# A reciprocal moved up inside a group, and GpSimd's pair products held until VectorE has copied the state

**Profiler page.** The page is one execution under the profiler, slowest core; times in us unless marked ns, Lnnn a source line. Parts: engine busy times, 40 slices in busy tenths (PEclk is TensorE's granted clock), DMA queues, the critical chain, the costliest instruction groups (busy, mean ns, idle before and its releaser), DMA issues.

```text
span 3441.4 us, 95480 instructions
## 1 busy us (share of the span) xinstructions
PE 3320.2 (96%) x36960; PEld 2501.6 (73%) x36960; DVE 2615.3 (76%) x8088; ACT 2515.3 (73%) x5625; POOL 1542.5 (45%) x1547
## 2 busy tenths in 40 slices
PE   7898888997999999999999999999999999999999
PEld 4555555554788878878888887887888888788887
DVE  4666766667778788788778878878877887887886
ACT  5667776666677777777777777777777777777775
POOL 4444444445444444444444444444444444444443
PEclk9999999999999999999999999999999999999999
DMA  6666676656322222222222222222222222222211
GB/s 159 150 151 137 129 163 146 135 108 146 93 63 63 71 71 63 69 68 66 63 73 68 63 70 70 63 66 71 67 63 73 67 63 68 70 66 66 69 45 43
DMA packets 292068, 294.13 MB, mean 85 GB/s; under 512 B 43072, under 2 KB 223648, under 8 KB 291104
## 3 DMA queue, kind: packets, MB, share of 16 engines
q1 hardware_dynamic: 291616, 288.01, 35.1%
HBM read 104.89 MB, written 58.73 MB: 48 GB/s over the span
## 4 chain that ended last, share of the span: by engine, by line
PE 74%; DVE 1%; ACT 0%; issue 0%; DVEq 0%; ACTq 0%
PE f_ps L1664 19%; PE f_ps L1774 17%; PE f_ps L1786 10%; PE f_ps L1751 6%; PE f_ps L1730 4%; PE f_ps L1691 3%; PE f_ps L1669 3%; PE f_ps L1709 3%; PE f_ps L1740 2%; PE f_ps L1698 2%; PE f_ps L1779 2%; PE f_ps L1713 2%; PE f_ps L1758 1%; PE f_ps L1650 0%; DVE cosine L1365 0%; PE f_ps L1651 0%
## 5 line engine op out<-in xcount | busy, mean ns | idle before, releaser
L1286 POOL TENSOR_TENSOR turned<-qk,rot 128x256 f32<-128x256 f32 x512 | 437.1, 872 | 1258.3 <-ACT qk L1535 1232.9
L1774 PEld LDWEIGHTS f_ps<-hnT,w_s 128*128 128x128 f32 x5120 | 591.7, 192 | 62.6 <-issue 59.8
L1774 PE MATMUL f_ps<-hnT,w_s 128*128 128x128 f32 x5120 | 592.5, 275 | 2.1 <-DVE hnT L1453 2.1
L1397 DVE CUSTOM_DVE_ANT_0 pr<-f_ps,masks_s 128x192 f32<-128x192 f32 x1024 | 323.0, 353 | 346.0 <-PE f_ps L1698 346.0
L1568 ACT ACTIVATE pr<-pr,nmax,rnorm 128x192 f32<-128x192 f32 x1024 | 545.2, 535 | 36.6 <-DVE nmax L1404 36.6
L1414 DVE TENSOR_SCALAR pr<-pr,rsum 128x192 f32<-128x192 f32 x1024 | 441.1, 492 | 9.1
L1664 PE MATMUL f_ps<-wqkv_s,early_s 128*128 128x512 f32 x768 | 351.9, 594 | 3.0 <-ACT qk L1535 1.9
L1786 PE MATMUL f_ps<-w_s,act_u 128*128 128x256 f32 x1536 | 352.7, 379 | 0.0
L1664 PE MATMUL f_ps<-wqkv_s,hT 128*128 128x512 f32 x768 | 350.6, 592 | 0.0
L710 ACT ACTIVATE weights<-t_ps,four_s 128x1024 f32<-128x1024 f32 x320 | 326.6, 1134 | 26.6 <-PE t_ps L864 26.6
L1293 POOL TENSOR_TENSOR rnorm<-ssq,f_mhalf 128x8 f32<-128x8 f32 x128 | 249.7, 1951 | 136.4 <-DVE ssq L1375 136.4
(11 more groups left out here) (176 smaller groups left out, 7048.1 us busy)
## 6 DMA issues: line engine op xcount, KB each, us to landing
qkT<-parts_dram SPq DMA_DIRECT2D x384, 128.0 KB, 6.0
vw<-vw SPq DMA_DIRECT2D x314, 128.0 KB, 2.4
late_s<-late_s SPq DMA_DIRECT2D x314, 128.0 KB, 2.5
parts_dram<-shared SPq DMA_DIRECT2D x64, 384.0 KB, 2.7
kT<-kT SPq DMA_DIRECT2D x62, 256.0 KB, 2.6
late_s<-late_s SPq DMA_DIRECT2D x62, 256.0 KB, 2.7
xnT_dram<-xnT SPq DMA_DIRECT2D x8, 1025.0 KB, 6.0
early_s<-x_dram SPq DMA_DIRECT2D x8, 1024.0 KB, 7.9
```

The costliest lines, as they stand in the source:

```text
L1286: g.tensor_tensor(turned[:, heads, f], qk[:, heads, z], sines, ALU.mult).then_inc(done, 1)
L1397: last = v.tensor_tensor_reduce(out=chances(h), in0=ps[:, SCORES[p], k * 256:k * 256 + BAND], in1=mask_of(it)[:, HALF - k * HALF:HALF - k ...
L1774: last = mm(ps[:, UP[j // 2], o:o + P], w1_s[:, l, c, half * FULL + j * P:half * FULL + j * P + P], hnT[:, c, :], start=(c == 0), stop=(c ...
```

**Starting point.**

| what | before |
|---|---|
| median of three runs | 3442.48 us (3441.48 to 3443.32) |
| the profiled execution, its own time | 3443.23 us |
| its span in the profile | 3441.4 us |
| mean granted TensorE clock | 0.995 |
| TensorE matmul busy | 3320.2 us (96%) |
| VectorE busy | 2615.3 us (76%) |
| ScalarE busy | 2515.3 us (73%) |
| GpSimd busy | 1542.5 us (45%) |
| first and last mask of the first part (L492) start at | 53.0 us and 839.5 us |

**Task.**

```
def taylor_feature_map(x):                 # 16 features -> 1 + 16 + 16 + 120
    x2 = x[..., :, None] * x[..., None, :]
    off = x2[..., IU, JU]                  # the pair products
    diag = jnp.square(x)
    return jnp.concatenate([ones, x / RRD, diag / (RD * R2), off / RD], axis=-1)

xn = layernorm(x)                          # x: 8 x 1024 x 256, 16 heads of 16
q, k = taylor_feature_map(xn @ Wq.T), taylor_feature_map(xn @ Wk.T)
kv = jnp.cumsum(k[..., None, :] * v[..., :, None], axis=2)
y = jnp.einsum('bhtD,bhtdD->bhtd', q, kv)
denom = jnp.sum(q * jnp.cumsum(k, axis=2), axis=-1, keepdims=True) + EPS
y = y / denom
attn = y @ Wo.T
return x + attn + local_transformer(xn)    # 2 layers, the second part
```

**Modification.** GpSimd's `pairs` waits for `state_ready` (VectorE has copied the turned state of the group before) where it waited for `state_ps` (TensorE has summed that state). VectorE inverts the denominators of group 0 inside group 1, ahead of `keep_state`, where it did so at the end of group 1. The denominators of group 1 and 2 are inverted where they were.

```diff
@@ gpsimd, pairs(b, group)
                 if b or group:
-                    pool.wait_ge(state_ps, b * GROUPS + group)
+                    pool.wait_ge(state_ready, b * GROUPS + group)
@@ vector, attention(b, following), for g in range(GROUPS)
                     mask_diagonals(g, 3)
+                    if g == 1:
+                        invert_den(b, 0)
                     keep_state(g)
                     mask_diagonals(g, 4)
                     turn_state(g)
                     add_before(g, 0)
                     if g + 1 < GROUPS:
                         other_rows(g + 1)
-                    if g >= 1:
+                    if g >= 2:
                         invert_den(b, g - 1)
```

**Estimate beforehand.** ScalarE's squares and TensorE's matmuls were taken as the bound within a group. 0.7 - 0.3 + 1.2 + 1.2 = 2.8 us a block, less 0.4, gives 2.4; times 8 is 19 us: 3424 us, range 3415 to 3437 us.

**Effect.** The edit hardly moved the run time (-0.24%).

The changed kernel takes 3431.20 us (median of 6 runs, 3429.98 to 3433.85) against 3441.98 us for the kernel before (6 runs, 3437.62 to 3449.22). The ratio is 0.9976 with a 95% interval of 0.9966 to 0.9986: 0.24% faster, 8 us by the ratio and 10.8 us by the medians. The profiled execution took 3430.89 us, with a span of 3429.1 us, 12.3 us shorter than before.

What follows compares the result with a forecast made beforehand.

Steps and rivals of the forecast that it cites:

- The copy of the state without GpSimd beside it: End of group 0: with GpSimd's products starting later, VectorE's wide mask runs alone; claimed gain 0.7 us a block.
- Its price: Groups 1 and 2: with the products moved onto VectorE's other rows, a late first mask may give back 0.3 us.
- The start of group 3: Twelve loads leave about 2.8 us sooner, so TensorE's wait goes: 1.2 us a block, plus 1.2 us for the clock.
- less 0.4 us for the reciprocal ahead of the state's copy: Group 1: inverting group 0's denominators before the state's copy costs 0.4 us a block, taken off 2.8 us.
- strongest way to the other side: Denominators' read behind group 2's twelve loads: VectorE waits about 1 us; with the clock's dip staying elsewhere, 3450 us.

**Why the prediction was wrong.**

The prediction was 3424 us, from a sum of 19 us under before; the kernel gained 10.8 us by the medians and 8 us by the ratio (0.9976, interval 0.9966 to 0.9986), with 3431.2 us inside the range that was given. The direction was right, the size about twice too large: the gains came as forecast (24.2 us against 24.8 us), the losses were taken at 5.6 us and measured 11.8 us.

**What made the kernel faster.** The main cause is that the twelve loads of group 3 leave the queue earlier, since the write ahead of them waits for an earlier reciprocal. They left 3.4 us behind the state's rows of group 1 and now leave 0.5 us behind them, TensorE no longer waits for them (15.3 us in 9 waits before; after, one wait of 5.3 us at the very first group is left), and the time between the last squares of group 2 and 3 falls from 133.0 to 115.8 us in sum over the eight blocks. In a variant of the changed kernel, with the reciprocal behind the state's copies (ratio 0.9963), these loads alone were held back to about their old place: that sum went back to 135.6 us and the ratio to before rose to 1.0010 (1.0000 to 1.0019).

**The copy of the state without GpSimd beside it: right.** The prediction gave it 0.7 us a block, 5.6 us in all. The time from group 3's last square to that of the next block's group 0, seven intervals, is 4.4 to 7.1 us shorter in the six traces with GpSimd's later start, and 0.3 us shorter in the one with the earlier reciprocal alone. The whole change's first trace has 6.4 us of it and 0.5 us more ahead of block 0. The mask beside it went from 2.84 to 1.22 us. That GpSimd's work moves onto VectorE's small operations was also foreseen: one of them went from 0.39 to 1.10 us. The Trainium skill's page "SBUF — State Buffer", section "SBUF: two separate sides", explains this by one port pair that the two engines take in turn and hold for a whole instruction. The trace before agrees: the mask of 2.84 us began at 582.15 under a product that ended at 583.91, and ended 1.08 us behind it, while GpSimd's next product took 1.62 us where the one after it, of the same size, took 0.64 us.

**Its price: right in the whole change, wrong by itself.** The prediction subtracted 0.3 us a block for late masks. With GpSimd's later start alone, the reciprocal in its old place, the time between group 1 and 2 was 116.3 us (116.5 us before), so late masks cost next to nothing there. But alone the later start made the kernel slower, 1.0037 (1.0025 to 1.0049). The reciprocal stands there behind the small operations that the products slow down, so group 3's loads left 1.5 us later, TensorE waited 2.62 us for them instead of 1.22 us in the block looked at, and the time between group 2 and 3 rose to 150.0 us. The prediction added the parts up as if they did not depend on each other. The earlier reciprocal alone gave 1.0007 (0.9997 to 1.0017). Neither part shows a gain alone, and together they gain 0.24%.

**The start of group 3: right in total, not in its split.** The prediction had 1.2 us for the wait and 1.2 us for the clock in every block, 19.2 us in all; the measured gain is 17.2 us. Before, the clock fell to its lower level of 1.2 GHz at this place in three of the eight blocks only. There the interval was 17.5 to 19.8 us, in four others 15.6 to 16.0 us and in one 14.9 us, against 14.5 us now. So the wait alone was worth some 1.4 us a block (15.9 against 14.5 us) and the lower clock another 1.6 us in two blocks; in the first block a wait of 2.5 us and the lower clock cost 5.3 us together. That is about 6 us for the clock, where the prediction had 9.6 us, and 11 us for the wait.

**The step that failed: the losses, "less 0.4 us for the reciprocal ahead of the state's copy", with nothing for the earlier loads.** With the 0.3 us for the masks the prediction had 0.7 us a block, 5.6 us, on the loss side. The measured loss is 11.8 us, in two places; in a second trace of the changed kernel it is 14.7 us (13.7 and 1.0 us).

- *Group 1 to 2, 7.2 us.* The prediction took the earlier departure of group 3's loads to be free. It is not: for some ten microseconds they keep the DMA engines full, for seven or more of these no 16 KB instruction packet moves, and TensorE then stands still in some blocks with no engine to wait for. That TensorE ran out of instructions is inferred from this. Such gaps were there before too, 5.5 us in all between group 0 and 1, but none between group 1 and 2; now three there make 4.3 us. With the loads early the time between group 1 and 2 was 123.5 to 136.6 us in five traces; with the loads late it was 115.8 to 116.5 us in three, among them the kernel in which only the start of the loads, and of the queue behind them, was changed: 123.5 us with them free, 115.8 us with them held.
- *Group 0 to 1, 4.6 us (1.0 us in the second trace).* The cause of this part is not shown. Two things stand there. TensorE's own gaps rose from 5.5 to 9.1 us. And the prediction named a danger, a reciprocal that waits for a read behind twelve loads, as its strongest way to the other side, at "about 1 us", outside the sum. The wait came in 7 of 8 blocks, 9.7 us in total, up to 2.4 us. The read was issued at 581.19 and the reciprocal could not start before 588.10. The sum needed the time at which the read lands, and the prediction had read it: the loads of group 2 kept the DMA engines busy until about 598 us in the trace of before, and VectorE was free at 597.3 us. With the reciprocal behind the state's copies the wait was gone, the time between group 0 and 1 was no shorter (131.9 and 127.0 us against 131.5 and 127.9 us), and the ratio was 0.9961 and 0.9963 instead of 0.9976, in both measurements of each. The intervals overlap (0.9946 to 0.9977 and 0.9949 to 0.9977 against 0.9966 to 0.9986 and 0.9965 to 0.9987), so this is about 5 us and not settled. Part of the 9.7 us may never have been to be had: in one block without the wait a gap of TensorE's own of 1.36 us held up the same copy.

**What stays open.** Why the earlier reciprocal alone loses more between group 1 and 2 (136.6 us) than the whole change (123.7 and 130.2 us) was not tried; its trace is of the slowest of twelve executions. Why early loads keep the instruction packets away longer than late ones, which fill the DMA engines as much, was not tried either. It varies from one execution to the next: of the whole change's two traces one has 6.5 us more than the other between group 1 and 2.

**What to carry to other kernels.**

Before an instruction is moved ahead of another on an engine, look up when its input lands and put that moment into the sum: here a small read behind a dozen loads, issued at 581.19, let the reciprocal start only at 588.10. Follow each part of a change through the queue that stands behind it; here each of the two parts needed the other, and either alone gained nothing. And an earlier load is not free even where its buffer is: with a burst that filled the DMA engines earlier, TensorE stood still longer with no engine to wait for (13.4 us against 8.1 us), so look for idle time of TensorE that no other engine ends, before and after.

**What the runs showed of the hardware.**

- TensorE stood still for up to 3.41 us with no engine to wait for, and all 72 such gaps of 0.6 us and more in eight traces have a 16 KB instruction packet 2.2 to 3.5 us ahead of their end, behind 6 us in which loads held the sixteen DMA engines for 94% of the time and more. In the first part they added up to 8.1 us before, 13.4 us after, and 17.7 us with the earlier reciprocal alone.
- At the start of group 3, waits of 0.9 to 1.3 us for the loads left the granted clock up in four of six blocks before. With the loads held back, waits of 1.1 to 1.7 us left it up in five of five and waits of 2.2 to 2.3 us brought it to 1.2 GHz in three of three; with GpSimd's later start alone, waits of 2.6 to 3.4 us did so in six of six, for 3.4 or 6.8 us each. In this last kernel the lower level was granted for 44.2 us of the first part, before for 23.8 us, after for 10.2 us.
- VectorE's operations beside GpSimd's products: a mask of 128x1024 took 2.84 us instead of 1.22 us, a two-operand operation on 128x256 0.82 us instead of 0.42 us, and one on 128x16 1.10 us instead of 0.39 us.
